# Keys and values of a block renewed by DMAs on the sync queue in place of ScalarE copies

### Which function is being tuned?

```python
def layer0(x, ctx):
    q = layernorm(x, gx, bx) @ Wq          # 16 heads of 32
    f = layernorm(ctx, gf, bf)
    w = softmax(q @ (f @ Wk).T / sqrt(32)) # over the 77 rows of the context
    return x + w @ (f @ Wv)

def layer1(x, ctx):
    q = x @ Wq1.T + bq
    k, v = ctx @ Wk1.T + bk, ctx @ Wv1.T + bv
    a = softmax(q @ k.T / sqrt(32)) @ v
    return layernorm(a @ Wo.T + bo + x) * g + b
```

### What does the change do?

The five ScalarE copies of each block and layer (`renew_kv`, spread over the steps of a round) are gone. In their place the sync queue issues four DMAs for the keys and one for the values, SBUF to SBUF, at fixed places in its order: those of layer 1 around the first store of a round, those of layer 0 after the third load. The semaphore is split into one for keys and one for values.

```diff
+            def renew_keys(l, b):
+
+                if not exists(b):
+                    return
+                n = b // PER_BATCH
+                if exists(b - 1):
+                    sp.wait_ge(s_scores, unit(l, b - 1, UNITS - 1))
+                else:
+                    sp.wait_ge(s_clear, 11)
+                    sp.wait_ge(s_klow, 2 * KC)
+                a = k_all[l]
+                src = a[:, n] if isinstance(n, int) else a[:, bass.ds(n, 1)].squeeze(1)
+                for j in range(GH):
+                    r = slice(j * HD, (j + 1) * HD)
+                    sp.dma_start(k_now[l][r, :, :, j * C:(j + 1) * C], src[r]).then_inc(s_know[l], 16)
+
+            def renew_values(l, b):
+
+                if not exists(b):
+                    return
+                n = b // PER_BATCH
+                if exists(b - 1):
+                    sp.wait_ge(s_pv, unit(l, b - 1, UNITS - 1))
+                else:
+                    sp.wait_ge(s_place, 16 * len(places) * 2)
+                src = v_all[l][:, n] if isinstance(n, int) else v_all[l][:, bass.ds(n, 1)].squeeze(1)
+                sp.dma_start(v_now[l][:], src).then_inc(s_vnow[l], 16)
+
             def round_(m):
 
+                renew_keys(1, m - 1)
                 store(m - 2, 0)
+                renew_values(1, m - 1)
                 keep(m + 1, 0)
                 store(m - 2, 1)
                 store(m - 2, 2)
...
                 keep(m + 1, 2)
                 load(m + 2, 2)
+                renew_keys(0, m + 1)
+                renew_values(0, m + 1)
                 keep(m + 1, 3)
                 load(m + 2, 3)
...
                     if u == 0:
-                        pe.wait_ge(s_kv[layer], b * RENEWALS + GH)
+                        pe.wait_ge(s_know[layer], b * KEYS + KEYS)
...
                 if u == 0:
-                    pe.wait_ge(s_kv[layer], b * RENEWALS + RENEWALS)
+                    pe.wait_ge(s_vnow[layer], b * 16 + 16)
...
-                        if layer == 0:
-                            for part in {0: (0,), 1: (1, 2), 2: (3,), 4: (4,)}.get(u, ()):
-                                renew_kv(1, m - 1, part)
-                        else:
-                            for part in {0: (0,), 1: (1,), 2: (2, 3), 4: (4,)}.get(u, ()):
-                                renew_kv(0, m + 1, part)
```

More of the change, by code:

```diff
@@ L87, in build @@
     SLOTS = slot
-    RENEWALS = GH + 1
+    KEYS = 16 * GH
     def is_int(n, top):
@@ L282, in build @@
         s_fin = sem("result_steps")
-        s_kv = [sem(f"kv_now_ready{l}") for l in range(2)]
+        s_know = [sem(f"keys_now_ready{l}") for l in range(2)]
+        s_vnow = [sem(f"values_now_ready{l}") for l in range(2)]
         s_ctx = sem("context_loaded")
@@ L874, in apply_last @@
                                scale=rstd2[:, t:t + 1]).then_inc(s_applied, 1)
[L876 to L895, removed]
-                else:
-                    act.activation(v_now[layer][:], src, ACT.Copy).then_inc(s_kv[layer], 1)
             def exponent(layer, b, u):
```

### What did one profiled run look like?

How to read it: one execution, slowest core, us unless ns; L and a number is a source line. 1 busy time by engine, 2 the same in 40 slices (tenths; PEclk the granted TensorE clock), 3 DMA queues, 4 the chain that set the end, 5 groups by cost and what they waited for, 6 DMA issues and landing times.

```text
span 1289.3 us, 29725 instructions
## 1 busy us (share of the span) xinstructions
PE 1191.2 (92%) x9968; PEld 983.4 (76%) x9968; DVE 1083.5 (84%) x2371; ACT 788.4 (61%) x1407; POOL 481.4 (37%) x783
## 2 busy tenths in 40 slices
PE   5877899999999999999999999999999999999796
PEld 4656688787787878788787888788787878788674
DVE  5757888888888888888888888888888888888875
ACT  3345665757566666667566666766666666665542
POOL 5202313525262433526252433525252342515242
PEclk9979999999999999999999999999999999999998
DMA  6343010202011020202011020202011020100001
GB/s 211 70 92 125 22 53 18 83 9 81 16 50 39 24 73 16 81 8 73 24 41 49 24 73 8 89 8 73 16 41 56 16 81 9 59 9 26 9 17 42
DMA packets 53620, 61.88 MB, mean 48 GB/s; under 512 B 24085, under 2 KB 24597, under 8 KB 53577
## 3 DMA queue, kind: packets, MB, share of 16 engines
q1 hardware_dynamic: 53577, 61.31, 15.0%
HBM read 26.44 MB, written 16.78 MB: 34 GB/s over the span
## 4 chain that ended last, share of the span: by engine, by line
PE 68%; DVE 17%; issue 7%; ACT 3%; SPq 2%; DMA 2%; DVEq 0%; POOL 0%; POOLq 0%; ACTq 0%
PE misc L597 27%; PE misc L705 14%; PE scores L725 10%; PE turned L735 7%; PE heads_out L753 6%; DVE xT L1089 4%; DVE probT L1124 3%; DVE top L1109 3%; PE scores L691 3%; SPq L394 2%; DVE prob L1117 2%; ACT q_all L864 1%; DVE x L1146 1%; DMA xin<-xnew 1%; DVE rden L1132 1%
## 5 line engine op out<-in xcount | busy, mean ns | idle before, releaser
L597 PE MATMUL misc<-xT,w_q 128*128 128x512 f32 x1476 | 388.9, 408 | 11.3 <-DVE xT L1089 9.9
L597 PEld LDWEIGHTS misc<-xT,w_q 128*128 128x128 f32 x1476 | 268.7, 189 | 72.7 <-DVE xT L1089 14.7
L725 PE MATMUL scores<-k_now,q_all 128*128 128x308 f16 x1536 | 246.2, 297 | 23.5 <-DVE xT L1089 17.3
L907 ACT ACTIVATE probT<-turned 128x384 f16<-128x384 f32 (+1 forms) x512 | 194.3, 434 | 119.0 <-PE turned L735 118.6
L1124 DVE TENSOR_TENSOR probT<-turned,probT 128x384 f16<-128x384 f32 (+1 forms) x512 | 235.9, 461 | 4.1 <-ACT probT L907 4.0
L902 ACT ACTIVATE prob<-prob 128x616 f32<-128x616 f32 x256 | 184.9, 722 | 51.5 <-DVE prob L1117 51.0
L1117 DVE TENSOR_TENSOR prob<-scores,top 128x616 f32<-128x616 f32 x256 | 203.4, 795 | 12.4
L735 PE MATMUL turned<-ident,prob 128*128 128x128 f32 x1280 | 185.1, 276 | 25.0 <-DVE probT L1124 21.2
L705 PE MATMUL misc<-w_o,cT 128*128 128x512 f32 x756 | 201.8, 410 | 0.1
L1109 DVE TENSOR_REDUCE top<-scores 128x8 f32<-128x616 f32 x256 | 199.8, 781 | 1.2 <-PE scores L725 1.1
L735 PEld LDWEIGHTS turned<-ident,prob 128*128 128x128 f32 x1280 | 151.8, 141 | 60.3 <-DVE probT L1124 17.1
(11 more groups left out here) (117 smaller groups left out, 1402.8 us busy)
## 6 DMA issues: line engine op xcount, KB each, us to landing
xnew<-x SPq DMA_DIRECT2D x64, 256.0 KB, 2.7
xin<-xnew SPq DMA_DIRECT2D x64, 256.0 KB, 2.7
result<-zc SPq DMA_DIRECT2D x64, 256.0 KB, 2.0
x1b<-w_turned SPq DMA_DIRECT2D x2, 1024.0 KB, 8.6
x<-w_turned SPq DMA_DIRECT2D x1, 1024.0 KB, 6.7
x<-wk SPq DMA_DIRECT2D x1, 1024.0 KB, 8.2
x1b<-wv SPq DMA_DIRECT2D x1, 1024.0 KB, 5.3
x<-wq SPq DMA_DIRECT2D x1, 1024.0 KB, 5.4
```

What stands on the lines that cost most here:

```text
L597: mm = pe.matmul(dst, w[a][:, k, g * P:(g + 1) * P], act[b][:, k, :], start=(n == 0), stop=(n == 3 * KC - 1))
L725: mm = pe.matmul(scores[:, half, g, 0:GK], q[i][:, 2 * half + g, t * P:(t + 1) * P], k_now[layer][:, j, 2 * half + g, :], start=(r == 0), ...
L907: act.activation(probT[HI][u % 2][:, a:z], turned[:, part, 0:z - a], ACT.Copy).then_inc(s_phigh, 1)
```

### What were the times without the change?

| | us |
|---|---|
| median of 3 runs (lowest, highest) | 1290.0 (1289.39, 1291.47) |
| span of the profiled execution | 1289.3 |
| PE busy (matmul) | 1191.2 (92%) |
| DVE busy | 1083.5 (84%) |
| ACT busy | 788.4 (61%) |
| POOL busy | 481.4 (37%) |
| chain that ended last | PE 68%, DVE 17%, issue 7%, ACT 3%, SPq 2%, DMA 2% |
| the chain's last placement of values in the start, issue to landing (`v_all<-q_all`, at 59.81) | 3.80 |
| copies of x on the sync queue, issue to landing (`xin<-xnew`, median) | 2.7 |
| first maximum of scores on VectorE (L1109) | 89.43 |
| a key copy on the chain, at 131.77 (L894) | 0.73 |

### Faster or slower?

Run time went up by 1.1%.

The changed kernel takes 1303.2 us (median of 4 runs, 1302.5 to 1304.2) against 1289.7 us of the kernel before (4 runs): ratio 1.0106, interval 1.0091 to 1.012, so 13.5 us slower. The spans of the two profiled executions are 1302.1 and 1289.3 us, a difference of 12.8 us. The new lines L432 and L444 are the key and value DMAs; L741 is the scores (L725 before), L396 the load of x (L412), L408 the copy of x (L424), L613 the projections (L597), L1096 the maximum of the scores (L1109), L895 the exponential (L902).

The account below looks back on a forecast made before the run. TensorE was taken to bound steady rounds, VectorE close behind, and sync-queue transfers the first 110 us; 1290 + 15 (later start) - 2.5 (coming back) = 1302.5 us, range 1297 to 1308.

Parts of the forecast that it names:

- Nothing to win in the steady rounds: Steady rounds: of about 141 us of ScalarE copies removed, nearly none lies on the path; ScalarE idled 1.66 and 0.53 us afterwards.
- Nothing to lose there: Steady rounds: the replacing transfers are issued some 20 us before their first reader, so about nothing is expected.
- The key transfers: First round: four key transfers, about 0.45 us issue each, end near 100.7; landing takes 2.7 to 3.8, scores near 103.8.
- The start of the softmax chain: First block: VectorE's first maximum moves from 89.43 to about 105 us, so the chain starts 15 us later.
- What comes back: Start: about 1 us of waiting on loads of x and about 1.5 us of key copies at 131.77 are regained.
- The other side: Start recovered because loads of x set the pace up to 115 us: about 1286 us; faster by over 0.2% given 0.06.
- ScalarE's relief: VectorE-bound steps: less ScalarE work shortens each by some tenths, part of the rival's way to about 1286 us.

### Why was the prediction right?

The main cause is the order of the sync queue in the first round. The first block's keys stand there behind three copies and three loads of x, each load held until its copy has landed, so they are issued at 97.15 us and the first scores start at 101.7 us; TensorE stands still for 18.75 us before them. With that block's keys and values issued earlier, and everything else as in the change, the kernel took 1288.8 us. With ScalarE's copies kept everywhere and that block alone put at the late place, it took 1303.4 us, as against 1303.2 us for the change.

- **The forecast.** It was 1302.5 us, slower than the 1290 of before, with a range of 1297 to 1308; 1303.2 us was measured. The mechanism was the one named: the first keys wait in the sync queue behind the loads of x, and the whole first block with them. That the sum came within 1 us is in part luck: the later start was put 1 us too high, and what comes back of it 1.3 us too high.
- **Nothing to win in the steady rounds: right.** The forecast said that ScalarE was idle after its copies anyway. ScalarE's busy time fell by 133 us (141 by the forecast), its waits for TensorE's projections in the steady 850 us grew from 113.3 to 157.1 us, and TensorE's own waits there are the same to 0.1 us (on VectorE's split of x into a high and a low part before the scores: 10.8 us both times). With all renewals as DMAs and the first block's in time, the ratio to the kernel before was 0.9989 (0.9978 to 1.0), so that the gain is 0.2% at most.
- **Nothing to lose there: right.** The 5 transfers per block and layer raise the DMA share from 0.11 to 0.16, but the keys of a layer are issued 28 us or more ahead of their reader in the steady rounds (some 20 by the forecast), 14 us in the second block (133.97 and 148.12), and TensorE waits for them only once, at the first scores.
- **The key transfers: right sum, wrong terms.** The forecast took 5.2 us from the issue of the third load to the first scores (0.45 us of issue per transfer, 2.7 to 3.8 us of landing). It was 4.95 us, with 0.7 us per issue and 2.2 us of landing, counted from the start of the last issue. The Trainium skill, "DMA: Bandwidth & Descriptors", section "Anatomy of one DMA — SWDGE (gpsimd) path", gives for another kind of queue, GpSimd's, a fixed 2.0 us and bytes over 436 GB/s. For 38.5 KB that makes an estimate of 2.1 us; the trace's 2.2, on the sync queue, is near it.
- **Where the sync queue waits.** The keys had no unmet wait of their own from 60 us on, since they were issued at 60.43 when they stood earlier in the queue, and yet they left at 97.15 in the change, behind a load's wait for its copy. The same section of the Trainium skill says that "any semaphore wait happens on the issuing sequencer before dispatch"; the trace agrees.
- **The start of the softmax chain: 15 us later by the forecast, 14.0 us measured** (first maximum from 89.43 to 103.41). The forecast took the third load at 98.58 us, as in the kernel before; it left at 96.73, and the keys with it. The five profiles of this case differ by about as much in the queue's second placement of values (67.07 to 68.83 us), so a part of this may be one profile against another. The forecast's reason why the first maximum stood at 89.43 and not earlier, a value copy of ScalarE that held up a query, is borne out, for half of what it seems: with that copy gone and the keys in time the first maximum stood at 84.61, but 2.4 of these 4.8 us are the last projection, which began at 80.22 in place of 82.63. From its start to the first maximum took 6.80 us with the copy and 4.39 without it.
- **What comes back: 2.5 us by the forecast, 1.2 us measured.** From the first to the eighth exponential took 23.64 us before and 22.99 after, 0.65 us less, most of it VectorE's wait of 0.49 us for a load of x, where 1 us was forecast. The key copies that the chain showed in the start of the second block were put at 1.5 us; from the last queries to the scores took 4.75 us before and 4.20 after, so only 0.55 us came back, because VectorE then took the three splits of x one behind the other. 14.0 - 0.65 - 0.55 = 12.8 us is the difference of the two spans.
- **The other side.** The strongest way to a faster kernel was that loads of x and not the scores set the pace of the start. That is so once the keys are in time: VectorE then waits 2.67 and 1.14 us for the loads. With the keys at their late place the first three loads had landed by 99.4 us (2.7 us after issue), before the first scores at 101.7, and the keys set the pace. The forecast also gave this way a gain from ScalarE's relief, for 1286 us in all; with the keys in time the kernel took 1288.8.

### What carries over to other kernels?

An engine that is moved out of a job leaves a queue in which the job now stands in line: for every transfer put into an ordered queue, look up the waits of what stands ahead of it, in the first round apart from the steady ones. A place that has 28 us to spare in every steady round can be the last thing the start waits for. And time taken off an engine counts only where something waited for that engine; taking 133 us of work off ScalarE gained 0.2% at most here.

### What did the runs show of the hardware?

Issue time on the sync queue does not go by bytes: in the kernel after, a key transfer of 38.5 KB, in runs of 154 bytes, took a median of 0.62 us to issue, a value transfer of 396 KB, in rows of 3168 bytes, 0.55 us, and a load of 256 KB, in rows of 2 KB, 0.36 us. The forecast had 0.45 us for a key transfer.

After the 18.7 us of idleness TensorE's granted clock was 0.50 (1.2 GHz) from 101.6 to 110.6 us, and the first six score matmuls took 1.71 us against 0.96 us at the full 2.4 GHz in the same place when the keys and values were issued earlier. These 0.75 us are part of the 14.0 by which the first maximum came later. From the first exponential on no cost of the clock shows: the eight took 0.65 us less than in the kernel before, which also ran a stretch at 0.50, from 91.8 to 96.5 us, after idle times of 3.18 and 1.32 us.

```profile
82.90:101.60 18.70, 0.03 (x1) 0.00 (x0) 0.75 (x1) 0.69 (x1) 0.00 (x0) 0.60 0.49 146
101.60:105.20 3.60, 3.24 (x12) 1.63 (x12) 1.75 (x3) 0.12 (x1) 0.00 (x0) 0.50 0.45 174
105.20:110.60 5.40, 4.75 (x32) 4.01 (x33) 4.57 (x10) 2.85 (x7) 1.12 (x4) 0.50 0.63 225
110.60:116.00 5.40, 4.56 (x51) 3.27 (x49) 5.37 (x17) 4.18 (x8) 1.20 (x5) 1.00 0.02 5
```

These are stretches of the kernel after, with the columns of the windows above.
